# A graph layer's row stream: the same 1 MB groups as four spans of 2 KB packets instead of two of 4 KB

### Which function is being tuned?

```python
h = jnp.maximum(layernorm(x), 0.0)
hp = h @ W_in2f
Wij = (ssp(edge_attr @ Wf1 + bf1) @ Wf2 + bf2) * edge_weight     # ssp(v) = softplus(v) - log 2
m = segment_sum(hp[dst] * Wij, src, num_segments=100000)
m = ssp(m @ Wo1 + bo1) @ Wo2 + bo2
out = x + h + m
```

### What does the change do?

Each group of 1,024 rows is cut into `SPANS` pieces. With two spans a partition holds 4 neighbouring rows of each piece, 4,096 bytes in a row in HBM; with four spans it holds 2 neighbouring rows of each piece, 2,048 bytes. The tile in SBUF stays 8,192 bytes a partition, and the loads and the stores use the same mapping. No other line changes.

```diff
 GA = 8
-SPANS = 2
+SPANS = 4
 GR = GA * P
```

### What did one profiled run look like?

The page is one execution under the profiler, slowest core; times in us unless marked ns, Lnnn a source line. Parts: engine busy times, 40 slices in busy tenths (PEclk is TensorE's granted clock), DMA queues, the critical chain, the costliest instruction groups (busy, mean ns, idle before and its releaser), DMA issues.

```text
span 1413.3 us, 19159 instructions
## 1 busy us (share of the span) xinstructions
PE 1218.8 (86%) x5619; PEld 831.8 (59%) x5619; DVE 1128.2 (80%) x3437; ACT 942.7 (67%) x1867; POOL 1048.0 (74%) x804
## 2 busy tenths in 40 slices
PE   7878888889888888888888888884599999999993
PEld 2224566666666666666666666663376767666672
DVE  8998999999999999999999999993145545454542
ACT  0005899998999999999998999994243434344340
POOL 8877777777677777777777677754188888888886
PEclk9988999999999999999999999997799999999997
DMA  9999899998999999999998999994578787777765
GB/s 307 363 367 350 267 302 303 307 307 251 301 301 301 304 309 305 300 302 311 302 298 253 304 298 301 301 294 80 165 126 144 130 144 131 144 140 134 143 102 56
DMA packets 168873, 348.04 MB, mean 246 GB/s; under 512 B 20960, under 2 KB 105920, under 8 KB 168768
## 3 DMA queue, kind: packets, MB, share of 16 engines
q1 hardware_dynamic: 96640, 268.78, 55.8%
q0 software_dynamic: 72128, 78.02, 33.3%
HBM read 163.21 MB, written 183.53 MB: 245 GB/s over the span
## 4 chain that ended last, share of the span: by engine, by line
DVE 44%; POOL 23%; issue 15%; DMA 13%; PE 2%; ACT 1%; SPq 0%; DVEq 0%; POOLq 0%; ACTq 0%
POOL out_rows L434 19%; DVE stats L802 11%; DVE hs L978 10%; DMA segment_sums<-row_now,add_idx 9%; DVE stats L809 3%; DVE high_hot L858 3%; DVE edge_a L988 3%; DVE equal L947 3%; DMA xs<-in_x 3%; DVE msg L970 3%; DVE low_hot L857 3%; POOL segment_sums L405 2%; DVE edge_a L983 1%; POOL look_now L395 1%; POOL xg L385 1%
## 5 line engine op out<-in xcount | busy, mean ns | idle before, releaser
L475 ACT ACTIVATE ps_u<-xs,shift,rstd 128x256 f32<-128x256 f32 x784 | 406.4, 564 | 76.8 <-PE ps_u L631 47.6
L405 POOL DMA_INDIRECT segment_sums<-row_now,add_idx x196 | 314.8, 1606 | 143.4 <-DMA segment_sums<-row_now,add_idx 83.1
L434 POOL DMA_INDIRECT out_rows<-xg,out_idx x196 | 317.2, 1618 | 91.0 <-issue 62.7
L802 DVE BATCH_NORM_STATS2 stats<-xs 128x6 f32<-128x256 f32 x784 | 268.7, 409 | 3.7 <-DMA xs<-in_x 3.7
L978 DVE TENSOR_TENSOR hs<-ps_u,xs 128x512 f32<-128x512 f32 x392 | 258.3, 679 | 12.8 <-PE ps_u L636 12.7
L385 POOL DMA_INDIRECT xg<-in_x,dst_i x196 | 216.1, 1103 | 59.6 <-issue 58.0
L395 POOL DMA_INDIRECT look_now<-slot_table,look_idx x196 | 194.1, 990 | 62.1 <-issue 55.5
L636 PE MATMUL ps_u<-lone_parts,all_ones 128*128 128x512 bf16 x392 | 143.4, 386 | 69.0 <-ACT ps_u L475 66.1
L1061 DVE TENSOR_SCALAR edge_a<-edge_a 128x1024 f32<-128x1024 f32 x49 | 35.6, 727 | 195.9 <-ACT edge_a L560 195.9
L664 PE MATMUL ps_f<-wf_s,edge_a 128*128 128x256 f32 x784 | 182.3, 386 | 0.0
L760 PE MATMUL ps_u<-wo_s,edge_b 128*128 128x256 f32 x784 | 179.1, 382 | 2.4 <-DVE xg L1078 2.4
(11 more groups left out here) (131 smaller groups left out, 1919.9 us busy)
## 6 DMA issues: line engine op xcount, KB each, us to landing
xs<-in_x SPq DMA_DIRECT2D x98, 1024.0 KB, 8.3
out_rows<-hs SPq DMA_DIRECT2D x98, 1024.0 KB, 5.3
segment_sums<-zeros SPq DMA_DIRECT2D x5, 5280.0 KB, 48.3
row_now<-segment_sums SPq DMA_DIRECT2D x49, 528.0 KB, 3.8
attr<-in_attr_t SPq DMA_DIRECT2D x49, 128.0 KB
xg<-in_x,dst_i POOLq DMA_INDIRECT x196, 5.7
look_now<-slot_table,look_idx POOLq DMA_INDIRECT x196
segment_sums<-row_now,add_idx POOLq DMA_INDIRECT x196
```

The source lines that it names most:

```text
L405: pool.indirect_dma_start(sums[:, :], at(add_idx[:, q % RN, j:j + 1]), row_now[:, q % RN, j], None, compute_op=ALU.add).then_inc(added, 16)
L434: pool.indirect_dma_start(out[:, :], at(out_idx[:, q % 4, j:j + 1]), f_out_rows[:, q % 4, j], None, compute_op=ALU.add).then_inc(out_added ...
L475: ins = act.activation(ps_u[:, k, bass.ts(i, F)], xs[:, g % XS, a], ACT.Relu, bias=shift[:, q % 2, c:c + 1], scale=rstd[:, q % 2, c:c + 1])
L802: ins = dve.bn_stats(stats[:, q % 2, h * GA + a], xs[:, g % XS, a])
```

### How fast was the old version?

| quantity | before |
|---|---|
| median of three runs | 1414.61 us |
| profiled execution, its time and span | 1415.11 us, 1413.3 us |
| mean granted TensorE clock | 0.971 |
| busy: VectorE / ScalarE / TensorE / GpSimd | 1128.2 / 942.7 / 1218.8 / 1048.0 us |
| DMA moved | 348.04 MB in 168,873 packets |
| direct queue, share of 16 engines | 268.78 MB in 96,640 packets, 55.8% |
| indirect queue, share of 16 engines | 78.02 MB in 72,128 packets, 33.3% |
| idle of VectorE ended by a load of `xs` | 3.7 us |
| SyncE waits for VectorE's last part before a store | 674.1 us in 95 waits |

### What did the forecast say?

The prediction took VectorE, busy 766.03 of 780 us in the stream stage, to set the pace, with added DMA packets hidden. It summed 1414.6 + 0 to about 1415 us, range 1404 to 1434.

### Faster or slower?

New time over old: 1.0088, so slower.

The median went from 1409.77 us (14 runs, 1405.68 to 1416.11) to 1421.95 us (14 runs, 1416.84 to 1432.92). The ratio is 1.0088, with a 95% interval of 1.0071 to 1.0104: the kernel is 12.2 us slower. The time lies inside the stated range, and the change is under 1%, but the forecast of no change doesn't hold: the loss is clear of the noise.

The account below looks back on a forecast made before the run.

Parts of the forecast that it names:

- the stated range: Whole kernel: 1404 to 1434 us around the predicted 1415 us.
- the forecast of no change: Whole kernel: the change adds 0 to 1414.6 us, about 1415 us; chance of within 1% 0.79.
- VectorE's path gets no work from the change: Stream stage, 180 to 960 us: VectorE's instructions, shapes and order stay, so no term on its path is added or removed.
- that halving a packet costs little per byte: Loads and stores: 47 ns per KB for about 1 KB packets against 46 for mostly 4 KB ones, so little cost.
- the DMA side has room: Stream stage: engines at 0.98, yet 70 to 100 us moved 368 GB/s against the stream's 297, read as room.
- four load buffers hide a later landing: Stream stage: a group per 8.9 us, loads landing after 8.3 us; with four load buffers a somewhat later landing is hidden.
- VectorE sets the pace of the stage: Stream stage, 180 to 960 us: VectorE is busy 766.03 of 780 us and waits 3.7 us for loads of rows.
- The rival: Stream stage: halves cost 25% more engine time, VectorE waits on store buffers, near 1455 us; slower by over 1%: 0.15.

### Why the forecast of no change missed by 12 us

**Main cause.** Smaller packets take more DMA engine time for the same bytes, in a stage where the DMA share (the summed time of all packets over the time of 16 engines) is 0.98 and a load has under 1 us to spare. In 300 to 900 us the queue of loads and stores took 70.4% of 16 engines for 147.45 MB with 4 KB packets, 72.8% for 147.71 MB with 2 KB, and 77.0% for 145.87 MB with 1 KB. That is 6,758, 6,989 and 7,392 us of engine time, or 45.8, 47.3 and 50.7 ns per 1,000 bytes. For the packets added (34,910 and 103,472 beyond what the 4 KB kernel needs for the same bytes) it makes 6.3 and 6.8 ns each, nearly one constant. Over the whole kernel 50,176 packets more at 6.3 ns are 19.8 us for each of 16 engines, and 150,528 at 6.8 ns are 64 us. The kernel's time rose by 12.2 us (0.88%) with 2 KB packets and by 24 us (1.69%) with 1 KB.

**How it reaches the kernel's time is shown in part.** In the traced executions most of it is VectorE waiting for loads. They land 8.3, 8.6 and 9.1 us after issue with 4, 2 and 1 KB packets, and VectorE wants them after 9.1 to 9.3 us. Its waits for loads in the stream stage are 1.9, 5.9 and 11.0 us, while these executions took 1415.1, 1418.6 and 1428.4 us. The pair of 4 KB and 2 KB shows only 3.5 of the 12.2 us, so where the rest went in other executions isn't shown. Nor does the time follow the engine time in proportion: with 2 KB packets in the loads alone the queue took 72.1% and the kernel lost 0.20%.

The Trainium skill, "DMA: Bandwidth & Descriptors", section "Why small descriptors are slow (HBM only)", states a fixed overhead of about 3 cycles per packet beside one cycle per 32 bytes. An estimate from that page is 2 x 67 / 131, 2.3% more for 2 KB packets, and 4 x 35 / 131, 6.9%, for 1 KB. The same section names 32 bytes of metadata for each DMA operation; counted as one cycle more, the estimates are 2 x 68 / 132, 3.0%, and 4 x 36 / 132, 9.1%. The traces agree in kind and show a little more, 3.2% and 10.6%. The same page's Specifications put the smallest transfer for line rate at 512 bytes; here packets of 2 KB and 1 KB already cost time, and the measurement decides.

**Right: VectorE's path gets no work from the change.** Its instructions and their durations stayed (1128.2 and 1129.2 us busy). What it got are waits.

**The number was partly luck.** The forecast of 1415 us was the median of three runs before the change, 1414.6 us, plus nothing. Fourteen runs put the kernel before at 1409.8 us and the one after at 1421.95 us, so a start 5 us too high made the forecast look closer than its zero was.

**Wrong: that halving a packet costs little per byte.** The prediction set zero writes of about 1 KB at 47 ns per KB beside the 4 KB loads and stores at 46. The zero writes read no HBM and ran beside gathers only (2.88 MB of the 11.05 MB), without loads, stores of rows or accumulating writes. In the stream the term was 3.2% for 2 KB packets. It was put at nothing, because 46 and 47 ns were taken as equal, and a difference of about that size is the effect.

**Wrong: the DMA side has room.** The prediction set the 368 GB/s of the zeroing stretch against 297 GB/s of the stream. But gathers are in the 368, and at that rate the DMA share was 1.07. In the stream the share was 0.98 at 297 GB/s; it went to 1.00 at 297 GB/s with 2 KB packets and to 1.04 at 294 GB/s with 1 KB. Neither the rate of another mixture nor the distance of the share from 1 says how much room there is, as the share adds up overlapping packets. What showed the small room was the spare time of a load: with 4 KB packets it landed after 8.3 us and was wanted after 9.1.

**Wrong: four load buffers hide a later landing.** The statistics are taken one round ahead, so a load is wanted about 9.1 us after its issue and lands after 8.3. That is one group's time and not four. VectorE's waits for loads rose from 1.9 to 5.9 us, and to 11.0 us with 1 KB packets. Late loads aren't needed for a loss, though. With a fifth load buffer, and two buffers fewer for gathered rows, nobody waited for a load, and 2 KB packets cost 1.65% by the ratios (medians 1411.7 and 1439.7 us). There GpSimd's waits for accumulating writes rose from 64.4 to 90.7 us, its gathers fell behind, and VectorE waited 28.5 us for gathered rows. That is another bottleneck than the changed kernel has, so it doesn't measure what late loads cost in that kernel.

**Wrong by omission: VectorE sets the pace of the stage, but it doesn't end it.** The last stage starts when the last accumulating write has landed, 25 us after the stage's last rows are ready (998.9 against 974.0 us) and 26.4 us after them with 2 KB packets; from there to the end it is 414 us in both kernels. Pairs of accumulating writes follow one another by round trips of the DMA. Taking the 196 look-ups off GpSimd freed 173 us of its busy time in the stage and brought only 0.5%, with the cost of 2 KB packets still at 8.5 us; its waits for these writes grew from 81.0 to 330.9 us.

**The rival** that was named, halved packets with 25% more engine time and late stores, near 1455 us, had the right mechanism with the wrong size: 3.2% measured and not 25%, 12 us and not 40. It had VectorE waiting for stores that come back late; VectorE waited for loads and not once for a store.

**What stays open.** Small packets in the loads alone cost 0.20% and in the stores alone 0.08%, each within its interval of nothing; that both together cost more than the sum of the two is likely and not settled. How the 12 us divide between VectorE's waits and GpSimd's chain was seen in single executions only. With the load issued ahead of the store the kernel took 1598.5 us, at a DMA share of 0.87 and a granted clock of 0.93 in the stream stage; why 2 KB packets were the faster ones in that order (1478.6 us) isn't known. The accumulating writes landed after 7.5 us there with 4 KB packets and after 6.1 us with 2 KB.

### What carries over to other kernels?

Where the DMA share of a stage stands near 1, count packets and not only bytes: each packet added to a direct load or store took 6 to 7 ns of an engine here, and part of that came back as time, even at 2 KB. Look for the room in the spare time of the transfers, from landing to first use, at the stage's own mixture of traffic, and measure a ring of buffers in time from issue to first use, not in buffers. Giving one consumer more slack at another's cost can move the loss: here a fifth load buffer, paid for with two gather buffers, left the 2 KB kernel slower than before.

### What was not expected of the hardware?

- The order of one store and one load of 1 MB in the same queue decided 13%: store first, the store landed after 5.3 us and the kernel took 1411.5 us; load first, the store landed after 10.5 us and it took 1598.5 us (1551.6 to 1619.7). The DMA engines weren't full in that time: their share was 0.87 at 251 GB/s.
- In that order 2 KB packets beat 4 KB ones by 7.5% (1465.9 to 1517.2 us, all below the fastest run with 4 KB), against their 0.9% loss in the usual order.
- A serial chain of accumulating writes kept its pace when a third of GpSimd's work was taken out. Its pairs came every 8.7 us beside the stream, every 8.6 us without the look-ups, and every 6.5 us when the stream was over. There is one pair for each group of rows, and the stream's groups came every 8.8 us, yet a pair started up to 31 us after its rows were ready, so the chain wasn't held up by them. What ties the two rates together was not tried. The Trainium skill, "DMA: Bandwidth & Descriptors", section "Issuing engines are not separate DMA queues", says that DMAs of all issuing engines run on the same 16 DMA engines and interleave; that agrees with the waits for accumulating writes in the indirect queue, which rose from 81.0 to 84.3 us when the direct queue's packets were halved, and to 90.7 us with 1 KB packets.
